# Graph layers: the source's part from bf16 one-hots and three bf16 parts, and the chunk's loads in the loop's tail

## The chip, the cores and the metric

The kernel runs on one core of a Trainium2 chip. Its metric is device microseconds of one execution. One profiled execution is read instruction by instruction.

## What is computed

Four networks on a graph of 3125 nodes and 103125 edges, each followed by a layer norm. The change is in the first, a message-passing network of four layers:

```
h = h @ W_in + b_in
def layer(hc, p):
    m = concatenate([hc[row], hc[col]], axis=1)
    m = silu(m @ w1 + b1)
    m = silu(m @ w2 + b2)
    agg = segment_sum(m, row, num_segments=N)
    z = silu(concatenate([hc, agg], axis=1) @ m1 + c1)
    return hc + z @ m2 + c2
```

Here `row` is the source of an edge and `col` its target, the message has 64 features and h has 128. Attention with equivariant factors, a second message-passing network over the edges sorted by target ("d"), and a degree-normalised convolution follow.

## The kernel before

A first part sorts the edges by source ("s") and by target and packs 832 tiles of 128 edges for either order. It also writes per-edge rows (`slots`), of which 28 columns are features that later networks use.

**The product of w1 is taken on nodes.** `m @ w1` is the sum of a source's part and a target's part. After every layer the node stage (L1607 on) forms both for all 25 blocks of 128 nodes: the source's part with the bias goes to `ptab` in SBUF (f32, L1702; before layer 0, L761), the target's part to `xr` in DRAM and, in `sq`, to SBUF. At turn 2 of a layer's loop DVE splits `sq` into three bf16 parts `qs3` whose sum is the f32 value (L1461 to L1464).

**The message loop** (`edge_messages`, L1236 on) makes 104 turns per layer, each of eight tiles. Every engine runs its own instruction stream, and a turn works on several groups of tiles at different stages: index i at turn i + 3 in the gather, i + 4 in the two silus, i + 5 in the sum. Turns 0 to 7 and 100 to 108 are written out, turns 8 to 99 are a hardware loop unrolled by four. Per turn:
- SP loads the keys of eight tiles into `kr` (L1257, two buffers).
- DVE compares them with the lane numbers into one-hots: `near_oht` in bf16 (L1387), `oht` in f32 (L1388), and for the sum `oh` (L1393).
- TensorE, in this order: transposes the last sum of parts (L1302), does the gather (`gather_p`, L1469), multiplies by w2 (L1328, L1330), sums messages by source into PSUM (L1339). The gather is the source's part of eight tiles, one matmul of 64 columns each (L1474 for the four "fetched" tiles, L1478 for the four "near" ones), and for the near tiles the target's part out of `qs3`, two bf16 matmuls of 192 columns each, a window of two blocks (L1481). Which block a matmul reads is a number in a register, loaded per turn (L1442, L1454).
- POOL fetches the target's part of the four fetched tiles from `xr` by indirect DMA (L1285).
- DVE adds the parts out of PSUM (L1403, L1409); ACT does the silus (L1356, L1368).

**The openings.** Extra work is hung into written-out turns. At a layer's start `chunk_first` reads the chunk of the last layer's loads into tables, PE turns it and ACT copies it. At turn 2 SP stores the turned chunk (`features_out_sp`, L1802) and loads weights; at turn 5 ACT issues the loads of the next chunk (`chunk_in_act`, L1756: two DMAs of 2 MB in pieces of 112 bytes) in layers 0 to 2. In the last layer SP loads the node list at turn 3 (`cuts_in_sp`), DVE works on it at turn 7, SP stores the result at turn 7.

A DMA that an engine issues stands in its instruction stream, and the next instruction of that engine waits until it is issued.

Of the kernel before, what the change touches and what calls it, by code (L numbers as in the profile page):

```python
# [52 lines left out]
AHEAD = 4  # L53
CH = 5
# [90 lines left out]
def build(nc, x_in, src_in, dst_in, ea16, ea64, ea9, L0_W_in, L0_b_in, L0_eW1, L0_eb1, L0_eW2, L0_eb2, L0_nW1,  # L145
# [3 lines left out]
    with ExitStack() as ctx:  # L149
# [47 lines left out]
        nullsb = sb("nullsb", [3, D], BF16)  # L197
# [58 lines left out]
        hcur = sb("hcur", [HID, CHN])  # L256
        ptab = sb("ptab", [P, NB * D])
# [68 lines left out]
        def edges_dve():  # L326
# [4 lines left out]
            dve.memset(nullsb[:], 0.0)  # L331
# [404 lines left out]
        def first_products():  # L736
# [7 lines left out]
            node_products(hT, w1)  # L744
# [5 lines left out]
        def node_products(of, wide):  # L750
# [7 lines left out]
            def products_dve():  # L758
                for i in range(NCH):
                    dve.wait_ge(product.sem, product.n + i + 1)  # L760
                    dve.tensor_tensor(  # L761
                        ptab[:, i * CH * D:(i + 1) * CH * D].rearrange("p (b f) -> p b f", f=D), out_of(i)[:, :, 0, :],
                        b1[:].unsqueeze(1).broadcast_to([P, CH, D]), ALU.add).then_inc(p_kept.sem, 1)
# [450 lines left out]
        oh = sb("oh", [P, W, P])  # L1214
        z1T = sb("z1T", [HID, CHN])
# [16 lines left out]
        turnedc = [chunks.enter_context(nc.sbuf_tensor(f"turnedc{j}", [GT * FD, CHUNK // GT * P], F32)) for j in range(2)]  # L1232
        qs3 = chunks.enter_context(nc.sbuf_tensor("qs3", [P, NB, 3, D], BF16))
        near_oht = chunks.enter_context(nc.sbuf_tensor("near_oht", [P, SPAN, NEAR * P], BF16))

        def edge_messages(o, numbers, local, feature=None, opening={}):  # L1236
# [13 lines left out]
            def messages_sp():  # L1250
                def turn(k):
                    if k.live(0):
# [7 lines left out]
                        if k.fixed and k.t == 3 and "nodes" in opening:  # L1260
                            opening["nodes"]()
                        if k.fixed and k.t == 7 and "later" in opening:
                            opening["later"]()
# [25 lines left out]
            def messages_pe():  # L1289
# [53 lines left out]
                for b in range(SUMS // 512, 8):  # L1343
                    pe.matmul(bank[b][:, :], onesb[:], nullsb[:].unsqueeze(1).broadcast_to([3, W, D]), start=True, stop=True)
                turns(pe, n, depth, lead, turn, AHEAD)

            def messages_act():
                def turn(k):
                    if k.fixed and k.t == 5 and "act" in opening:
                        opening["act"]()  # L1350
# [20 lines left out]
            def messages_dve():  # L1371
                def turn(k):
                    if k.fixed and k.t == 7 and "dve" in opening:
# [6 lines left out]
                    if k.live(3):  # L1380
# [7 lines left out]
                        dve.tensor_scalar(oht[:], kr[j][:, 0:W * P], lane[:, 0:1], None, ALU.is_equal).then_inc(oht_set.sem, 1)  # L1388
# [80 lines left out]
        def gather_p(bl, win):  # L1469

            for x in range(2):
                for t in (2 * x, 2 * x + 1):
                    at = x * 3 * 512 + 2 * 3 * D + t % 2 * D
                    pe.matmul(PS[:, at:at + D], oht[:, t * P:(t + 1) * P], ptab[:, bass.ds(bl[t] * D, D)],  # L1474
                              start=t % 2 == 0, stop=True, skip_group_check=True)
# [1253 lines left out]
```

## Time and profile before

| | us |
|---|---|
| median of 3 runs (lowest, highest) | 8578.16 (8568.17, 8592.06) |
| the profiled execution | 8557.68 |
| its span, first to last instruction | 8555.9 |
| the four graph layers | about 1560 to 4600 |

| engine | busy us | share of the span |
|---|---|---|
| PE (TensorE, matmuls) | 7204.9 | 84% |
| PEld (TensorE, weight loads) | 6026.9 | 70% |
| POOL | 5510.4 | 64% |
| DVE | 4525.5 | 53% |
| ACT | 2652.9 | 31% |

Busy time leaves out register, branch, semaphore and DMA-issuing instructions; the view by source line lists those of TensorE's sequencer as PEldq. PE and PEld are one engine's two sides and overlap. "issue" as the reason of an idle time means that the engine waited for nothing else that the profile shows. [...]

### The profile page before, as it was taken

What the parts mean: (1) busy time and instruction counts of PE and PEld (TensorE: products, weight loads), DVE (VectorE), ACT (ScalarE), POOL (GpSimd) and SP (SyncE); (2) the same over time, 40 slices, a digit from 0 to 9 for tenths busy, and PEclk for the clock granted to TensorE, in tenths of its full rate; (3) what the DMA queues carried; (4) which work ended last, traced back from release to release, by engine and by line L of the source; (5) the groups of instructions that cost most, each with busy time, mean ns of one, the idle gap of its engine ahead of it and who ended that gap; (6) DMA issues with size and microseconds to landing.
All of it is one profiled execution on the core that took longest, in us unless ns stands there. A gap on an engine that the chain in (4) does not pass through costs nothing. (4 is left out here: it accounts for less than half of the span.)

```text
span 8555.9 us, 163367 instructions
## 1 busy us (share of the span) xinstructions
PE 7204.9 (84%) x44009; PEld 6026.9 (70%) x44010; DVE 4525.5 (53%) x9563; ACT 2652.9 (31%) x4990; POOL 5510.4 (64%) x5115
## 2 busy tenths in 40 slices
PE   0588788899899979998998999999996364899998
PEld 0344444688689969888896788888885363888883
DVE  8734000366456636654664888888887482222221
ACT  3344444211111111121112555555553470111110
POOL 0366666577667746775776777777776566777760
PEclk9888888799899969996998999999998795666668
DMA  8544455522332342222223888888886351222234
GB/s 265 164 168 166 159 176 178 105 85 84 84 94 85 81 85 81 84 70 83 86 84 91 231 248 242 241 239 248 246 237 149 100 156 53 59 58 60 60 57 165
DMA packets 744010, 1156.07 MB, mean 135 GB/s; under 512 B 291673, under 2 KB 459461, under 8 KB 736125
## 3 DMA queue, kind: packets, MB, share of 16 engines
q1 hardware_dynamic: 315433, 688.82, 25.8%
q0 software_dynamic: 173312, 258.47, 12.7%
q10 hardware_dynamic: 255058, 206.29, 8.9%
q8 instruction: 98, 1.61, 0.1%
q14 instruction: 109, 0.89, 0.0%
HBM read 871.38 MB, written 281.63 MB: 135 GB/s over the span
## 5 line engine op out<-in xcount | busy, mean ns | idle before, releaser
L1285 POOL DMA_INDIRECT gx_l<-xr,gi_l x2496 | 2692.4, 1079 | 1265.4 <-issue 576.0
L2034 PE MATMUL psum<-cw,xa 128*128 128x256 f32 x6656 | 1523.5, 385 | 20.6 <-DVE xa L2120 16.0
L2034 PEld LDWEIGHTS psum<-cw,xa 128*128 128x128 f32 x6656 | 1251.4, 192 | 232.3 <-issue 70.7
L878 POOL DMA_INDIRECT ein<-edge_rows,edge_at x832 | 810.1, 974 | 723.2 <-DMA edge_rows<-rows_e 305.4
L1177 POOL DMA_INDIRECT counts<-pair_n,pair_at x832 | 905.4, 1088 | 341.6 <-issue 232.2
L2021 POOL DMA_INDIRECT gx<-xr,gi x832 | 891.9, 1072 | 338.9 <-issue 241.1
L2091 ACT COPY xT<-psum 32x512 f32<-32x512 f32 x1664 | 955.8, 574 | 353.3 <-PE psum L2059 336.2
L1403 DVE TENSOR_REDUCE pre_s_l<-psum 128x128 f32<-128x384 f32 x832 | 425.1, 552 | 1137.0 <-PE psum L1481 1137.0
L1368 ACT ACTIVATE msg_l<-psum 128x512 f32<-128x512 f32 x520 | 310.5, 597 | 2077.4 <-PE psum L1330 2077.4
L1356 ACT ACTIVATE h_l<-psum 128x512 f32<-128x512 f32 x520 | 310.4, 597 | 1248.3 <-PE psum L1302 1161.2
L1330 PE MATMUL psum<-w,h_l 128*128 128x128 f32 x4160 | 685.8, 315 | 0.0
L1330 PEld LDWEIGHTS psum<-w,h_l 128*128 128x128 f32 x4160 | 577.2, 215 | 137.0 <-issue 137.0
L1478 PE MATMUL psum<-ptab,oht 128*128 x3328 | 651.7, 279 | 0.0
L1481 PE MATMUL psum<-qs,near_oht 128*128 x3328 | 572.6, 256 | 0.0
L1339 PE MATMUL psum<-msg_l,oh 128*128 128x64 f32 x4160 | 560.1, 294 | 0.0
L1339 PE MATMUL psum<-msg_l,oh_b_l 128*128 128x64 f32 x4160 | 556.5, 293 | 0.0
L2120 DVE TENSOR_TENSOR xa<-xT,shb 128x512 f32<-128x512 f32 x832 | 536.7, 686 | 37.2 <-DVE sh_last L2150 14.8
L1339 PEld LDWEIGHTS psum<-msg_l,oh 128*128 128x128 f32 x4160 | 555.1, 215 | 0.0
L1339 PEld LDWEIGHTS psum<-msg_l,oh_b_l 128*128 128x128 f32 x4160 | 550.6, 213 | 0.0
L1478 PEld LDWEIGHTS psum<-ptab,oht 128*128 128x128 f32 x3328 | 535.8, 203 | 0.6
L1412 DVE TENSOR_TENSOR pre_s_l<-psum,gx_l 128x512 f32<-128x512 f32 x104 | 71.9, 692 | 871.8 <-PE psum L2568 660.2
L1474 PE MATMUL psum<-ptab,oht 128*128 x3328 | 502.5, 276 | 23.6 <-DVE oht L1388 22.2
(435 smaller groups left out, 11599.9 us busy)
## 6 DMA issues: line engine op xcount, KB each, us to landing
kr<-keyrow_s SPq DMA_DIRECT2D x416, 384.0 KB
slots<-eo SPq DMA_DIRECT2D x208, 568.0 KB, 2.9
wkv<-slots ACTq DMA_DIRECT2D x208, 568.0 KB
shb<-shT SPq DMA_DIRECT2D x1664, 64.0 KB
vtab<-kv ACTq DMA_DIRECT2D x208, 256.0 KB
v_in<-vtab SPq DMA_DIRECT2D x104, 512.0 KB, 3.5
counts<-zeros SPq DMA_DIRECT2D x25, 1600.0 KB, 7.0
gx_l<-xr,gi_l POOLq DMA_INDIRECT x2496, 2.4
```

The costliest lines, as they stand in the source:

```text
L878: e_loaded[j][t // PAIR].at(pool.indirect_dma_start(ein[j][:, t, :], None, erow, bass.IndirectOffsetOnAxis(ap=edge_at[:, i * EW + t:i * EW ...
L1177: counted_in[j].at(pool.indirect_dma_start(counts.rearrange("(n a) -> n a", a=1), bass.IndirectOffsetOnAxis(ap=pair_at[:, c:c + 1], axis=0 ...
L1285: pool.indirect_dma_start(gx[j][:, c_, :], None, xr, bass.IndirectOffsetOnAxis(ap=gi[j][:, c_:c_ + 1], axis=0)).then_inc(rows_in[j][h].sem ...
L1330: ins = pe.matmul(bank[2][:, q * P:(q + 1) * P], h1[:, q * P:(q + 1) * P], w2[:], start=False, stop=True, skip_group_check=True)
L1339: ins = pe.matmul(PS[:, bass.ds(summed_in[t] * D + SUMS, D)], ohs[j][:, t, :], msg[j][:, t * D:(t + 1) * D], start=False, stop=True, skip_ ...
L1474: pe.matmul(PS[:, at:at + D], oht[:, t * P:(t + 1) * P], ptab[:, bass.ds(bl[t] * D, D)], start=t % 2 == 0, stop=True, skip_group_check=True)
L1478: pe.matmul(PS[:, at:at + D], oht[:, (NEAR + t) * P:(NEAR + t + 1) * P], ptab[:, bass.ds(bl[NEAR + t] * D, D)], start=False, stop=True, sk ...
L1481: ins = pe.matmul(PS[:, at:at + 3 * D], near_oht[:, u, t * P:(t + 1) * P], qs3[:].rearrange("p b s f -> p (b s f)")[:, bass.ds((win[t] + u ...
L2021: pool.indirect_dma_start(gx2[r][:, t, :], None, xr2, bass.IndirectOffsetOnAxis(ap=gi1[j][:, t:t + 1], axis=0)).then_inc(rows_in1[r][h].se ...
L2034: ins = pe.matmul(bank[2 + p][:, t % 2 * OKV:(t % 2 + 1) * OKV], xa[j][:, c, t * P:(t + 1) * P], cw[:, c, :], start=c == 0, stop=c == KC - 1)
L2091: ins = act.copy(xT2[j][q * DQ:(q + 1) * DQ, h, :], bank[0][h * DQ:(h + 1) * DQ, :])
L2120: ins = dve.tensor_tensor(xa[j][:, c, :], xT2[j][:, c % 2, :], shb[j][:, c // 2, :], ALU.mult)
```

## The change

`ptab` becomes `ps3`, three bf16 parts per block side by side (hi, mid, low). A new helper `split_p` makes them on DVE in four steps, after each chunk of five blocks in the first products and in the node stages. For later networks `ptab` is a view of the same bytes. `oht` of the graph layers is written as bf16, into the first half of its bytes. In the gather a fetched tile takes three bf16 matmuls of 64 columns, one per part, that add up in PSUM; a near tile takes one bf16 matmul of 192 columns, and the three parts are added by the reduction that is there already. Openings move: the chunk's loads on ACT from turn 5 to turn 100, the node list on SP from turn 3 to 100, its stores from 7 to 103, DVE's work on it from 7 to 104. `nodes2` and `cut3` now lie in the chunk's buffers, `hcur` and `qk` in `oh`, and the zero matmuls read a zero corner of `w2`.

```diff
@@ -51,6 +51,7 @@
 AHEAD = 4
+LATE = 100
 CH = 5
@@ -253,8 +253,8 @@
         hT = sb("hT", [HID, NPAD])
-        hcur = sb("hcur", [HID, CHN])
-        ptab = sb("ptab", [P, NB * D])
+        ps3 = sb("ps3", [P, NB, 3, D], BF16)
+        ptab = ps3[:].rearrange("p b s f -> p (b s f)")[:, 0:2 * NB * D].bitcast(F32)
         qst = sb("qst", [P, CH, D])
@@ -741,13 +740,21 @@
             meet()
-            node_products(hT, w1)
+            node_products(hT, w1, in_parts=True)
             sp.wait_ge(w2_in.sem, w2_in.n)
...
 
-        def node_products(of, wide):
+        def split_p(i):
+
+            hi, mid, low = (ps3[:, i * CH:(i + 1) * CH, x, :] for x in range(3))
+            step(dve.tensor_copy(hi, qst[:]))
+            step(dve.tensor_tensor(qst[:], qst[:], hi, ALU.subtract))
+            step(dve.tensor_copy(mid, qst[:]))
+            step(dve.tensor_tensor(low, qst[:], mid, ALU.subtract))
+
+        def node_products(of, wide, in_parts=False):
 
@@ -758,9 +765,11 @@
                     dve.wait_ge(product.sem, product.n + i + 1)
-                    dve.tensor_tensor(
-                        ptab[:, i * CH * D:(i + 1) * CH * D].rearrange("p (b f) -> p b f", f=D), out_of(i)[:, :, 0, :],
-                        b1[:].unsqueeze(1).broadcast_to([P, CH, D]), ALU.add).then_inc(p_kept.sem, 1)
+                    to = qst[:] if in_parts else ptab[:, i * CH * D:(i + 1) * CH * D].rearrange("p (b f) -> p b f", f=D)
+                    dve.tensor_tensor(to, out_of(i)[:, :, 0, :], b1[:].unsqueeze(1).broadcast_to([P, CH, D]), ALU.add).then_inc(p_kept.sem, 1)
+                    if in_parts:
+                        dve.wait_ge(p_kept.sem, p_kept.n + i + 1)
+                        split_p(i)
 
@@ -1212,6 +1221,7 @@
         oh = sb("oh", [P, W, P])
+        hcur = oh[:].rearrange("p w q -> p (w q)")[:, 0:CHN]
         z1T = sb("z1T", [HID, CHN])
@@ -1230,6 +1240,7 @@
         turnedc = [chunks.enter_context(nc.sbuf_tensor(f"turnedc{j}", [GT * FD, CHUNK // GT * P], F32)) for j in range(2)]
+        ohtb = oht[:, 0:W * P // 2].bitcast(BF16)
         qs3 = chunks.enter_context(nc.sbuf_tensor("qs3", [P, NB, 3, D], BF16))
@@ -1257,9 +1268,9 @@
                             opening["sp"]()
-                        if k.fixed and k.t == 3 and "nodes" in opening:
+                        if k.fixed and k.t == LATE and "nodes" in opening:
                             opening["nodes"]()
-                        if k.fixed and k.t == 7 and "later" in opening:
+                        if k.fixed and k.t == LATE + 3 and "later" in opening:
                             opening["later"]()
@@ -1341,12 +1352,12 @@
                 for b in range(SUMS // 512, 8):
-                    pe.matmul(bank[b][:, :], onesb[:], nullsb[:].unsqueeze(1).broadcast_to([3, W, D]), start=True, stop=True)
+                    pe.matmul(bank[b][:, :], onesb[:], w2[0:3, D:D + D // 2].bitcast(BF16).unsqueeze(1).broadcast_to([3, W, D]), start=True, stop=True)
                 turns(pe, n, depth, lead, turn, AHEAD)
...
                 def turn(k):
-                    if k.fixed and k.t == 5 and "act" in opening:
+                    if k.fixed and k.t == LATE and "act" in opening:
                         opening["act"]()
@@ -1370,7 +1381,7 @@
                 def turn(k):
-                    if k.fixed and k.t == 7 and "dve" in opening:
+                    if k.fixed and k.t == LATE + 4 and "dve" in opening:
                         opening["dve"]()
@@ -1385,7 +1396,7 @@
                                 dve.tensor_scalar(near_oht[:, u, :], kr[j][:, W * P:keys_w], of[:, 0:1], None, ALU.is_equal)
-                        dve.tensor_scalar(oht[:], kr[j][:, 0:W * P], lane[:, 0:1], None, ALU.is_equal).then_inc(oht_set.sem, 1)
+                        dve.tensor_scalar(ohtb if near else oht[:], kr[j][:, 0:W * P], lane[:, 0:1], None, ALU.is_equal).then_inc(oht_set.sem, 1)
                     if k.live(5):
@@ -1468,14 +1479,16 @@
 
+            p_parts = ps3[:].rearrange("p b s f -> p (b s f)")
             for x in range(2):
...
                     at = x * 3 * 512 + 2 * 3 * D + t % 2 * D
-                    pe.matmul(PS[:, at:at + D], oht[:, t * P:(t + 1) * P], ptab[:, bass.ds(bl[t] * D, D)],
-                              start=t % 2 == 0, stop=True, skip_group_check=True)
+                    for part in range(3):
+                        pe.matmul(PS[:, at:at + D], ohtb[:, t * P:(t + 1) * P], p_parts[:, bass.ds(bl[t] * (3 * D) + part * D, D)],
+                                  start=t % 2 == 0 and part == 0, stop=True, skip_group_check=True)
                 for t in (2 * x, 2 * x + 1):
                     at = x * 3 * 512 + t % 2 * 3 * D
-                    pe.matmul(PS[:, at:at + D], oht[:, (NEAR + t) * P:(NEAR + t + 1) * P], ptab[:, bass.ds(bl[NEAR + t] * D, D)],
+                    pe.matmul(PS[:, at:at + 3 * D], ohtb[:, (NEAR + t) * P:(NEAR + t + 1) * P], p_parts[:, bass.ds(bl[NEAR + t] * (3 * D), 3 * D)],
                               start=False, stop=True, skip_group_check=True)
@@ -1489,14 +1502,16 @@
         cuts = ctx.enter_context(ExitStack())
-        nodes2 = cuts.enter_context(nc.sbuf_tensor("nodes2", [P, PC + 1], F32))
+        nodes2 = chunk[0][:].rearrange("p t r -> p (t r)")[:, 0:PC + 1]
         edges2 = cuts.enter_context(nc.sbuf_tensor("edges2", [P, 2], F32))
         edgerow = cuts.enter_context(nc.sbuf_tensor("edgerow", [1, 3, KQ], F32))
-        cut3 = cuts.enter_context(nc.sbuf_tensor("cut3", [P, 3, PC], BF16))
+        cut3 = chunk[1][:].rearrange("p t r -> p (t r)")[:, 0:3 * PC // 2].bitcast(BF16).rearrange("p (x n) -> p x n", x=3)
         cut_in, cut_set, cut_out, link_set = sig("cut_in"), sig("cut_set"), sig("cut_out"), sig("link_set")
...
             sp.wait_ge(features_out.sem, features_out.n)
+            sp.wait_ge(rows_out.sem, rows_out.n)
+            sp.wait_ge(chunk_read.sem, chunk_read.n)
             sp.wait_ge(first_node.sem, first_node.n)
@@ -1699,8 +1714,9 @@
                     dve.wait_ge(formed.sem, formed.n + i + 1)
-                    dve.tensor_tensor(ptab[:, i * CH * D:(i + 1) * CH * D].rearrange("p (b f) -> p b f", f=D), next_ps[:, :, 0, :],
-                                      b1[:].unsqueeze(1).broadcast_to([P, CH, D]), ALU.add).then_inc(p_kept.sem, 1)
+                    dve.tensor_tensor(qst[:], next_ps[:, :, 0, :], b1[:].unsqueeze(1).broadcast_to([P, CH, D]), ALU.add).then_inc(p_kept.sem, 1)
+                    dve.wait_ge(p_kept.sem, p_kept.n + i + 1)
+                    split_p(i)
 
@@ -1969,7 +1985,7 @@
         kv = [t2(f"kv{j}", [P, GT, OKV]) for j in range(2)]
-        qk = t2("qk", [P, GT, H * HD])
+        qk = oh[:, 0:GT, :]
         att = [t2(f"att{j}", [P, GT * H]) for j in range(2)]
...
```

## Rows read from the trace of the kernel before

**Rows 1.** Stretches: microseconds, busy PE, PEld, DVE, ACT, POOL, PEclk, DMA share, GB/s
```profile
1640.00:2250.00 610.00, 592.82 (x5214) 549.19 (x5214) 382.33 (x883) 117.62 (x197) 435.93 (x389) 1.00 0.30 83
...
3120.00:3180.00 60.00, 60.00 (x286) 55.41 (x286) 21.99 (x54) 6.39 (x11) 25.76 (x21) 0.50 0.26 55
3180.00:3780.00 600.00, 586.25 (x4971) 543.14 (x4970) 362.32 (x836) 111.84 (x188) 415.94 (x371) 0.96 0.29 81
```

**Rows 2.** The page's granted clock, in tenths, over 40 equal slices
```profile
PEclk9888888799899969996998999999998795666668
```

**Rows 3.** Groups by line in 1900 to 2200: busy us, mean ns, idle before
```profile
L1285 POOL DMA_INDIRECT gx_l<-xr,gi_l x194 | 215.5, 1111 | 86.1 <-issue 46.2 <-DVE gi_l L1377 32.5 <-DMA gx_l<-xr,gi_l 7.3
...
L1403 DVE TENSOR_REDUCE pre_s_l<-psum 128x128 f32<-128x384 f32 x98 | 50.1, 552 | 114.1 <-PE psum L1481 114.1
...
L1481 PEld LDWEIGHTS psum<-qs,near_oht 128*128 128x128 bf16 x385 | 40.3, 125 | 0.0
...
L1387 DVE TENSOR_SCALAR near_oht<-kr,lane 128x512 bf16<-128x512 bf16 x48 | 16.6, 346 | 0.0
```

**Rows 4.** By source line, 2015.7 to 2022: min/median/max ns, first to last start us
```profile
L1300 PEldq EVENT_SEMAPHORE  x2: 51/51/51, 2015.8 to 2021.8; - x2
...
L1474 PEldq FUSED_REGOPS  x4: 46/46/46, 2016.1 to 2017.3; - x4
...
L1327 PEldq EVENT_SEMAPHORE  x1: 51/51/51, 2018.2 to 2018.2; - x1
...
L1339 PEldq FUSED_REGOPS  x8: 55/55/60, 2018.5 to 2019.7; - x8
...
L1442 PEldq TENSOR_LOAD <-blk_s x3: 587/591/592, 2015.1 to 2021.2; - x3
```

**Rows 5.** By source line, whole execution: L1474
```profile
L1474 PEld LDWEIGHTS psum<-ptab,oht x3328: 186/192/338, 1573.9 to 4559.7; 128*128 128x128 f32 x196
...
L1474 PEldq FUSED_REGOPS  x1664: 46/46/51, 1573.8 to 4559.1; - x185
```

**Rows 6.** By source line, 3181.3 to 3186.5, at granted clock 0.50
```profile
L1474 PEldq FUSED_REGOPS  x4: 46/48/51, 3181.9 to 3183.2; - x4
```

**Rows 7.** Timeline of the weight loads of a gather: start us, us, what
```profile
2016.27 0.53 PEld L1474 LDWEIGHTS psum<-ptab,oht 128*128 128x128 f32 x4
2016.71 0.30 PEld L1478 LDWEIGHTS psum<-ptab,oht 128*128 128x128 f32 x2
2016.88 0.21 PEld L1481 LDWEIGHTS psum<-qs,near_oht 128*128 128x128 bf16 x2
2017.08 0.30 PEld L1478 LDWEIGHTS psum<-ptab,oht 128*128 128x128 f32 x2
```

**Rows 8.** Timeline of DVE: a node stage, and a step of the parts
```profile
2276.79 0.88 DVE L1698 SCALAR_TENSOR_TENSOR hT<-psum,c,hT 128x640 f32<-128x640 f32 x1 [3.53 <-PE psum L1636]
...
2302.65 1.83 DVE L1462 TENSOR_TENSOR sq<-sq,qs 128x1600 f32<-128x1600 f32 x1
```

**Rows 9.** Timeline of ACT at the heads of layers 0, 1 and 3
```profile
1589.52 18.16 ACTq L1763 DMA_DIRECT2D chunk<-slots  x2
1607.79 0.60 ACT L1356 ACTIVATE h_l<-psum 128x512 f32<-128x512 f32 x1 [18.08 <-issue]
...
2341.06 20.60 ACTq L1763 DMA_DIRECT2D chunk<-slots  x2
...
2380.41 0.60 ACT L1356 ACTIVATE h_l<-psum 128x512 f32<-128x512 f32 x1 [3.56 <-PE psum L1302]
...
3902.44 0.60 ACT L1356 ACTIVATE h_l<-psum 128x512 f32<-128x512 f32 x1 [3.56 <-PE psum L1302]
```

**Rows 10.** Timeline of SP's queue at the heads of layers 1 and 3
```profile
2310.85 0.34 SPq L1808 DMA_DIRECT2D slot_rows<-chunk  x1
...
2351.28 67.26 SPq L1257 DMA_DIRECT2D kr<-keyrow_s  x10
...
3846.57 0.34 SPq L1808 DMA_DIRECT2D slot_rows<-chunk  x1
```

More of the change, by code:

```diff
@@ L196, in build @@
         onesb = sb("onesb", [3, P], BF16)
-        nullsb = sb("nullsb", [3, D], BF16)
         no_node = sb("no_node", [1, 1])
@@ L330, in edges_dve @@
             dve.memset(onesb[:], 1.0)
-            dve.memset(nullsb[:], 0.0)
             emptied.at(dve.memset(no_node[:], -2.0))
```

## Prediction, made before the changed kernel had run

> **What bounds the kernel now.** The stretch view comes first [rows 1]. [...] ACT ran 197 instructions there, two per turn: 98.5 turns, 6.2 us each. Layer 1 to 3 read alike once their clock is at 1.00. Then the groups by line [rows 3] and TensorE's own instruction stream, which no busy share shows: its address instructions (FUSED_REGOPS), register loads and semaphore waits, in the view by source line [rows 4]. One turn, from one wait of L1300 (2015.8) to the next (2021.8, 6.0 us), reads: addresses of the gather from 2016.1, wait L1327 at 2018.2, addresses of L1339 2018.5 to 2019.7, register loads to 2021.8 (the last starts at 2021.2 and takes 0.59). There is hardly a gap. [...] L1339's eight addresses should take 8 x 0.13 = 1.05 us and take 1.4 to the next instruction. [...]
>
> **The gather in the sequencer.** Each matmul call whose address comes from a register costs one address instruction, whatever its number of passes: L1474 has 1664 of them for 3328 f32 weight loads [rows 5]. The 16 of one gather (L1474 4, L1478 4, L1481 8) go from 2016.1 to the wait at 2018.2: 2.1 us, 0.13 us each [rows 4]. [...] The change turns four f32 calls of 64 columns into 12 bf16 calls, each with an address of its own (block x 192 + part x 64), and four f32 calls into four bf16 calls of 192 columns. From 16 addressed matmuls they become 24: 8 x 0.13 = **+1.05 us** per turn. [...]
>
> **The gather in the array.** Four f32 passes take 2016.27 to 2016.71, 0.11 us each; a near tile (two f32 passes, two bf16 matmuls of 192 columns) 2016.71 to 2017.08, 0.37 us, the bf16 pair 0.20 of it [rows 7]. [...] A bf16 matmul of 64 columns stands in no row. From above it is the 0.10 us of 192 columns. From below: a bf16 weight load lasts 125 ns and an f32 one 192 [rows 3, 5], which scales 0.11 to 0.07, and I go down to 0.05. Twelve take 0.6 to 1.2 us where eight passes take 0.9. [...] **The array gains 0.5 us, but the sequencer needs 24 x 0.13 = 3.15 us for the same stretch**, so it sets the turn: 6.0 + 1.05 - 0.35 (slack) = 6.7 us, +0.7 on this one; I take +0.65 as the mean over the loop's turns, as those with a branch have some array time to give back. At clock 1.00 and ahead of the tails there are 352 turns (92, 92, 84, 84 of the 104 of each layer): **352 x 0.65 = +229 us**. With 0.35 to 0.75 it is +123 to +264.
>
> **Half-clock turns.** Layer 2 runs all of 3120 to 3180 at 0.50: ACT x11, 5.5 turns, 11 us each, bound by the array; the next 600 us, at 0.96, hold 48 us more of it [rows 1]. That is 10 turns, as many in layer 3, one each in layers 0 and 1: 22. The gather there falls from 4.7 to 3.3 us (twice the array's times, and never under the sequencer's 3.15): 22 x -1.4 = **-31 us**.
>
> **DVE and POOL in the loop.** L1388 writes bf16 and should come near twice the 345 ns of the 512-column bf16 store less one start: 0.5 us for 0.84. DVE waits 114.1 us in 48 turns, 2.4 us a turn, for the end of the gather [rows 3], so this is cover: worth nothing, and nothing is lost if the price stays. POOL's four gathers take 4 x (1.11 + 0.24 of issue) = 5.4 us [rows 3], under 6.7.
>
> **The three parts on DVE.** Four steps on 320 columns a chunk. On 1600 columns one takes 1.83 us [rows 8]; a fifth is 0.37, with a start 0.5: 1.5 to 2 us a chunk. In the node stage DVE idles 3.5 us before each h [rows 8]: hidden, and the last one lies beside the stores to xr. In the first products nothing covers it: +3 us (0 to 8). The zero matmuls keep their size, the aliases add no instruction, the two new waits of SP were met long before turn 100: 0.
>
> **The chunk's loads.** Issuing the two DMAs occupies ACT for 18.16 us in layer 0 and 20.60 in layer 1, ahead of a silu for which PE waits [rows 9]. Layer 0's second silu comes right behind it; without it one ordinary turn stands there: -18. In layer 1 the keys of turn 3 are queued on SP behind 40 us of stores (2310.85 to 2351.28), and they are late next. Layer 3, which loads no chunk, shows that head: fourth silu 55.9 us after SP's first store (3846.57, 3902.44), in layer 1 69.6 us (2310.85, 2380.41) [rows 9, 10]. -14 each for layers 1 and 2: together **-46 us** (-30 to -60). In the tail the same issue stands ahead of silu 96: 18 to 20 us, less some 1.6 that ACT would wait: 3 x 17.5 = **+52 us**. The data has 8 turns and the node stage, over 80 us, to land: hidden. On SP three key loads queue behind the node list's seven DMAs and are still two turns early; the node list's move takes 6 us from layer 3's head and puts 3 on its tail: -3.
>
> **The clock in the tail.** After stalls of this kind at the heads PE came back at 0.50, for a turn or two in layers 0 and 1 and for some 110 us in layers 2 and 3 [rows 1]. The tails must show the same: up to 7 turns at 9.7 us where 6.0 stood, +26, or two of them, +8: **+50 us** for three (12 to 80), +9 for node stages that begin slow, +4 for layer 3's seven tail turns.
>
> **Sum:** 229 - 31 + 3 - 46 + 52 - 3 + 50 + 9 + 4 = +267. On the profiled execution, 8557.7 us with a span of 8555.9, that is 8825; the runs' median is 20 us above it: 8578 + 267 = **8845 us**, own range 8770 to 8930.
>
> **Rivals.**
> (a) *The array stays the bound: faster.* If the parts' addresses cost nothing, a turn is the larger of array 5.5 and sequencer 5.65 us: -0.5 x 352 = -176, and with the other terms -176 - 31 + 3 - 46 + 52 - 3 + 50 + 9 - 4 = -146: **8432 us**. For it: the array is 97% busy and loses passes. Against: rows 4 to 6. It holds if 8 more matmuls need less than 0.35 us of sequencer. 10%.
> [...]
> (b) *The clock falls inside the loop: much slower.* The last message loop, on layer "d", lies at 5 and 6 tenths of full clock in the page's slices [rows 2], though TensorE is counted busy; the graph layers' loops hold 1.00 once they have it. With the sequencer as bound the array pauses in each gather. Half of the 352 turns at 9.7 for 6.85 is +500: **9345 us**. Against: the pauses are short and spread. It decides from the first fall in mid-loop. 12%.
> (c) *Shorter steps, or more slack:* the gather comes out even and only the moved loads count: 267 - 229 = +38: **8616 us**. 4%.
> That the change would not do what it says (the DVE store stays slow) moves nothing.
>
> **How the numbers follow.** Forecast 74%, (a) 10%, (b) 12%, (c) 4%. The range takes the forecast's own, (c), and of (b) falls over up to a fifth of the turns (+200): 8610 to 9060; outside lie (a) and most of (b). About 0.3% (26 us) can be told from no change: faster 10%, same 3%, slower 87%.
>
> **What would show it.** Right: 4992 address instructions for the fetched matmuls where 1664 stood; 3.1 us from the gather's first address to the next wait; 6.6 to 6.9 us from silu to silu at clock 1.00; TensorE idle by "issue" inside the gather; ACT's issue of 18 us before silu 96 and half clock behind it; a fourth silu near 56 us in the head. Wrong: turns under 6.2 us at full clock (a), 0.50 in mid-loop (b). The weakest terms are the 0.35 us of slack and the length of the half-clock phases.

## The result, and where the time went

The changed kernel takes **8895 us** (median of four runs, 8865 to 8951) against 8578 (four runs, 8568 to 8592): ratio 1.039, 95% interval 1.033 to 1.044. It is slower, 50 us above the forecast and inside the range. Ratios here and below compare a kernel with runs of the kernel before made beside it and leave out runs more than 1.5% above the fastest of their kernel, while medians are of all runs. All below is read in its profiled execution: 8871.2 us, span 8869.4, which is 313.5 us more than the span before. Line numbers have moved: L1474 is L1487 now, L1478 L1491, L1481 L1494, L1300 L1311, L1302 L1313, L1327 L1338, L1330 L1341, L1339 L1350, L1442 L1453, ACT's silus L1356 and L1368 are L1367 and L1379, its chunk loads L1763 are L1779.

First the granted clock, a share of full speed, over the page's 40 slices, as [rows 2].

```profile
PEclk9888888999899988988998899999998695565668
```

Then stretches, with the columns of [rows 1]: the loop of layer 0, the later loop of layer 1, and inside it one group of seven turns and the one turn behind it.

```profile
1660.00:2140.00 480.00, 466.62 (x3688) 384.33 (x3686) 245.43 (x624) 83.01 (x139) 331.02 (x280) 1.00 0.26 76
...
2500.00:3080.00 580.00, 562.74 (x4240) 471.24 (x4239) 283.60 (x720) 95.28 (x161) 380.41 (x321) 0.91 0.24 72
...
2704.50:2752.70 48.20, 46.48 (x374) 38.77 (x371) 24.80 (x63) 8.37 (x15) 31.76 (x27) 0.98 0.25 72
2752.70:2762.90 10.20, 10.20 (x60) 8.73 (x60) 3.54 (x9) 1.57 (x3) 6.10 (x6) 0.58 0.24 67
```

At clock 1.00 ACT runs 139 instructions in 480 us, two a turn: **6.9 us a turn**, where [rows 1] gave 6.2. PE is still called busy for 97% of it, yet its weight loads are busy for 80% and not 90%: the array has slack now, and "busy" does not show it. The last two rows are new. Layer 1 reads 0.91 as a whole, since one turn in eight takes 9.8 us at or near 0.50; no such single turn stands in a mid-loop of before.

The changed gather by source line, as [rows 4] (one turn) and [rows 5] (whole execution, first row):

```profile
L1487 PEldq FUSED_REGOPS  x4992: 46/46/51, 1585.3 to 4840.9; - x200
...
L1311 PEldq EVENT_SEMAPHORE  x1: 51/51/51, 1997.8 to 1997.8; - x1
...
L1487 PEldq FUSED_REGOPS  x12: 46/46/46, 1998.1 to 2000.3; - x12
...
L1494 PEldq FUSED_REGOPS  x8: 46/53/60, 1999.0 to 2001.1; - x8
...
L1338 PEldq EVENT_SEMAPHORE  x1: 51/51/51, 2001.2 to 2001.2; - x1
...
L1350 PEldq FUSED_REGOPS  x8: 55/55/60, 2001.5 to 2002.5; - x8
```

From the first address (1998.1) to the next wait (2001.2) are **3.1 us** for 24 addresses, 0.13 each, where 16 took 2.1. L1350's eight, which took 1.2 us from first to last in [rows 4], take 1.0. The timeline of weight loads (columns as [rows 7]) shows the array following the sequencer:

```profile
1999.79 0.72 PEld L1487 LDWEIGHTS psum<-ps,oht 128*128 128x128 bf16 x6
2000.53 0.10 PEld L1491 LDWEIGHTS psum<-ps,oht 128*128 128x128 bf16 x1
2000.66 0.26 PEld L1494 LDWEIGHTS psum<-qs,near_oht 128*128 128x128 bf16 x2
```

Six loads start within 0.62 us, 0.125 apart, though one lasts 0.096. ACT's timeline shows the head of layer 1 and then its tail (columns as [rows 9]):

```profile
2402.58 0.60 ACT L1367 ACTIVATE h_l<-psum 128x512 f32<-128x512 f32 x1 [4.25 <-PE psum L1313]
2423.05 0.60 ACT L1379 ACTIVATE msg_l<-psum 128x512 f32<-128x512 f32 x1 [19.86 <-PE psum L1341]
...
2434.21 0.60 ACT L1367 ACTIVATE h_l<-psum 128x512 f32<-128x512 f32 x1 [2.23 <-PE psum L1313]
2438.63 0.60 ACT L1379 ACTIVATE msg_l<-psum 128x512 f32<-128x512 f32 x1 [3.83 <-PE psum L1341]
2441.07 0.60 ACT L1367 ACTIVATE h_l<-psum 128x512 f32<-128x512 f32 x1 [1.84 <-PE psum L1313]
...
3097.91 17.10 ACTq L1779 DMA_DIRECT2D chunk<-slots  x2
3115.11 0.60 ACT L1367 ACTIVATE h_l<-psum 128x512 f32<-128x512 f32 x1 [16.87 <-issue]
3118.48 0.60 ACT L1379 ACTIVATE msg_l<-psum 128x512 f32<-128x512 f32 x1 [2.77 <-PE psum L1341]
3122.64 0.60 ACT L1367 ACTIVATE h_l<-psum 128x512 f32<-128x512 f32 x1 [3.56 <-PE psum L1313]
3127.20 0.60 ACT L1379 ACTIVATE msg_l<-psum 128x512 f32<-128x512 f32 x1 [3.96 <-PE psum L1341]
3129.38 0.60 ACT L1367 ACTIVATE h_l<-psum 128x512 f32<-128x512 f32 x1 [1.58 <-PE psum L1313]
```

The issue of 17.1 us stands ahead of silu 96, as forecast. What was not: the second turn behind it already takes 6.74 us (3122.64 to 3129.38). In the head, too, the second turn behind the stall takes 6.86 us (2434.21 to 2441.07), where before 11.1 us stood.

The starts of the 104 first silus of a layer (ACT's timeline) give 103 gaps. Summed for the first 8 (head), the next 87 (middle) and the last 8 (tail), in us:

| | head | middle | tail | all four layers against before |
|---|---|---|---|---|
| before, layers 0, 1, 2, 3 | 80, 95, 116, 105 | 542, 540, 559, 559 | 47 each | |
| after, layers 0, 1, 2, 3 | 55, 78, 78, 78 | 601, 631, 639, 633 | 69, 69, 70, 60 | -105, +305, +78 |
| e9_dummy_columns | 56, 77, 78, 78 | 601, 606, 606, 607 | 71, 71, 72, 56 | -107, +221, +81 |
| e12_pieces_dummies | 56, 76, 77, 73 | 601, 606, 606, 607 | 53, 53, 53, 60 | -113, +221, +30 |

After is +278 in the layers. The node stages between them give -7, all ahead of layer 0's first silu +10, all behind layer 3's last +32: 313 us.

### The profile page after: what moved, and what is told of

It reads as the page before. It is cut to its first block and busy times, and to the rows that moved or that the text cites. A ratio compares the mean times of both kernels' runs of the same rounds, so it can differ in the third digit from the quotient of the medians.

```text
span 8869.4 us, 166795 instructions
## 1 busy us (share of the span) xinstructions
PE 7525.9 (85%) x44009; PEld 6048.2 (68%) x44010; DVE 4427.6 (50%) x9642; ACT 2656.5 (30%) x4990; POOL 5594.9 (63%) x5115
## 5 line engine op out<-in xcount | busy, mean ns | idle before, releaser
L1296 POOL DMA_INDIRECT gx_l<-xr,gi_l x2496 | 2788.0, 1117 | 1471.9 <-DVE gi_l L1388 716.5
L1379 ACT ACTIVATE msg_l<-psum 128x512 f32<-128x512 f32 x520 | 310.6, 597 | 2338.3 <-PE psum L1341 2338.3
L1341 PE MATMUL psum<-w,h_l 128*128 128x128 f32 x4160 | 714.6, 324 | 0.0
L1341 PEld LDWEIGHTS psum<-w,h_l 128*128 128x128 f32 x4160 | 602.9, 223 | 143.6 <-issue 143.6
L1367 ACT ACTIVATE h_l<-psum 128x512 f32<-128x512 f32 x520 | 310.6, 597 | 1298.1 <-PE psum L1313 1245.7
L1494 PE MATMUL psum<-qs,near_oht 128*128 x3328 | 681.8, 272 | 0.1
L1487 PE MATMUL psum<-ps,oht 128*128 x4992 | 615.2, 206 | 52.0 <-DVE oht L1399 50.6
L1350 PE MATMUL psum<-msg_l,oh_b_l 128*128 128x64 f32 x4160 | 615.1, 313 | 0.0
L1350 PEld LDWEIGHTS psum<-msg_l,oh_b_l 128*128 128x128 f32 x4160 | 611.3, 233 | 0.0
L1487 PEld LDWEIGHTS psum<-ps,oht 128*128 128x128 bf16 x4992 | 470.4, 101 | 175.4 <-issue 56.5
L1350 PE MATMUL psum<-msg_l,oh 128*128 128x64 f32 x4160 | 551.0, 291 | 0.0
L1350 PEld LDWEIGHTS psum<-msg_l,oh 128*128 128x128 f32 x4160 | 545.4, 212 | 0.0
L1102 PE MATMUL psum<-kvw,ehid 128*128 128x256 f32 x1664 | 512.2, 461 | 0.0
```

The lines of the kernel that those rows point to most:

```text
L1102: ins = pe.matmul(PS[:, lo * 512 + t * OKV:lo * 512 + (t + 1) * OKV], ehid[j][:, t * P:(t + 1) * P], kvw2[:], start=False, stop=True, skip ...
L1296: pool.indirect_dma_start(gx[j][:, c_, :], None, xr, bass.IndirectOffsetOnAxis(ap=gi[j][:, c_:c_ + 1], axis=0)).then_inc(rows_in[j][h].sem ...
L1341: ins = pe.matmul(bank[2][:, q * P:(q + 1) * P], h1[:, q * P:(q + 1) * P], w2[:], start=False, stop=True, skip_group_check=True)
L1350: ins = pe.matmul(PS[:, bass.ds(summed_in[t] * D + SUMS, D)], ohs[j][:, t, :], msg[j][:, t * D:(t + 1) * D], start=False, stop=True, skip_ ...
L1487: pe.matmul(PS[:, at:at + D], ohtb[:, t * P:(t + 1) * P], p_parts[:, bass.ds(bl[t] * (3 * D) + part * D, D)], start=t % 2 == 0 and part == ...
L1494: ins = pe.matmul(PS[:, at:at + 3 * D], near_oht[:, u, t * P:(t + 1) * P], qs3[:].rearrange("p b s f -> p (b s f)")[:, bass.ds((win[t] + u ...
```

## Experiments: is it the addresses?

The rival said that the array stays the bound. **e1_fixed_parts** keeps all 24 matmuls and takes eight addresses away; **e2_one_part** takes the matmuls away too; **e6_low_fixed** takes four.

The first two lines below are e1's edit, the next two e6's, the last two e2's.

```diff
-p_parts[:, bass.ds(bl[t] * (3 * D) + part * D, D)],
+p_parts[:, bass.ds(bl[t] * (3 * D), D)] if part == 0 else p_parts[:, part * D:(part + 1) * D],
...
-p_parts[:, bass.ds(bl[t] * (3 * D) + part * D, D)],
+p_parts[:, bass.ds(bl[t] * (3 * D) + part * D, D)] if part < 2 else p_parts[:, part * D:(part + 1) * D],
...
-                    for part in range(3):
+                    for part in range(1):
```

> The changed kernel, but the second and third part of a fetched tile are read from a fixed block, so the gather has 24 matmuls and only 16 addresses (its output is not the reference's there). Sequencer theory (the address instruction sets the pace): the gather's sequencer time falls from 3.1 back to some 2.2 us, the turn at full clock from 6.77 to 5.7 to 6.0 us, the whole to 8430 to 8530 us. Rival (the 24 matmuls themselves cost it, in the array or by their dispatch): the turn stays at 6.8 us, the whole at 8860 to 8900 us.

> The changed kernel with the first part only for fetched tiles (the two smaller parts are left out of the sum): 16 matmuls, 16 addresses. Sequencer theory: as e1_fixed_parts, within 40 us, because the sequencer with 16 addresses is the bound in both: 8400 to 8500 us. If the matmuls cost the time and not their addresses, this one is fast (8450 us) while e1_fixed_parts stays near 8890.

> The changed kernel with only the third part of a fetched tile read from a fixed block: 24 matmuls, 20 addresses (the output is not the reference's there). Sequencer theory: halfway, 4 x 0.13 = 0.5 us less per turn than the changed kernel, a turn of 6.25 us at full clock, 8630 to 8720 us. Rival (matmul count): no change from 8895.

Measured: e1 8415 us, ratio to the kernel before 0.980 (0.972 to 0.989); e2 8421, 0.983 (0.975 to 0.992); e6 8620, 1.006 (1.001 to 1.010). The fetched matmuls' addresses and the loop of layer 0, in e1:

```profile
L1487 PEld LDWEIGHTS psum<-ps,oht x4992: 95/98/152, 1586.2 to 4362.4; 128*128 128x128 bf16 x200
...
L1487 PEldq FUSED_REGOPS  x1664: 46/46/51, 1586.1 to 4362.3; - x185
...
1660.00:2140.00 480.00, 457.67 (x4284) 391.46 (x4283) 293.38 (x724) 96.16 (x161) 366.91 (x331) 1.00 0.30 89
```

In e2:

```profile
1660.00:2140.00 480.00, 462.98 (x3677) 387.69 (x3677) 295.75 (x737) 97.77 (x164) 357.88 (x333) 1.00 0.31 89
```

In e6:

```profile
L1487 PEldq FUSED_REGOPS  x3328: 46/46/51, 1582.0 to 4556.7; - x196
...
1660.00:2140.00 480.00, 464.27 (x3984) 390.43 (x3985) 271.86 (x679) 89.59 (x150) 337.38 (x304) 1.00 0.28 82
```

The middle of layer 1 (87 gaps) is 516 us with 16 addresses, 560 with 20, 606 with 24 (e9's, as the changed kernel's holds the clock's falls): 0.51 and 0.53 us a turn for four addresses, **0.13 us each**. Eight matmuls more at fixed addresses cost nothing (e1 and e2 both 516). The rival (a) is out. As the line is straight down to 16 addresses, the sequencer is the bound there too, at 5.93 us a turn; before took 6.21, so its slack was 0.28 us. e1 and e6 came out 15 and 10 us under what was expected of them. The middles of e1, e2 and e6 hold none of the changed kernel's single turns at half clock.

**e9_dummy_columns** was made for the clock, and closes this question from the other side as well.

```diff
         def gather_p(bl, win):
 
             p_parts = ps3[:].rearrange("p b s f -> p (b s f)")
+            for _ in range(2):
+                pe.matmul(bank[0][:, :], near_oht[:, 0, 0:P], qs3[:].rearrange("p b s f -> p (b s f)")[:, 0:512], start=True, stop=True)
```

> The changed kernel with two more bf16 matmuls of 512 columns at a fixed address ahead of each gather, into a bank that the gather then overwrites. They give the array 0.43 us more of work in a turn, while the sequencer, which sets the turn, reads no address for them. This tests why the clock falls inside the loops of layers 1 and 3 of the changed kernel (10.2 us at granted clock 0.50 in every 58 us, and one turn of 9.8 us there). Theory: the array pauses in each gather while it waits for addresses, and the falls go with the thinner work: with the dummies the falls are fewer or gone, the turns at granted clock 1.00 stay at 6.8 to 6.9 us, and the time is up to 80 us lower than the changed kernel's. Rival 1: the falls have another cause (they stay, and the time is the changed kernel's or up to 40 us more). Rival 2: the dummies wait for a bank or delay the first address: each turn 0.2 to 0.4 us longer, +80 to +150 us.

Measured: 8797 us, ratio 1.021 (1.014 to 1.028). Its rows for the stretches of layers 0 and 1:

```profile
1660.00:2140.00 480.00, 462.36 (x3756) 377.37 (x3825) 246.57 (x626) 83.56 (x140) 330.80 (x278) 1.00 0.25 76
...
2500.00:3100.00 600.00, 561.75 (x4514) 458.91 (x4598) 297.52 (x756) 100.08 (x168) 399.91 (x338) 0.99 0.30 79
```

1024 more columns a turn change the turn at clock 1.00 by nothing (140 instructions for 139), and the falls in mid-loop are gone: 0.99 for 0.91. The table prices the falls at 305 - 221 = **84 us**; the two kernels' ratios, 1.039 and 1.021, have intervals that don't overlap. So TensorE does more and the kernel gets faster. That more columns end the falls is shown; why they came with 24 addresses in layers 1 to 3, and neither in layer 0 nor with 20 addresses, stays open.

## Experiments: the chunk's loads, and the clock behind a stall

**e3_chunk_at_5** puts only ACT's loads back into the changed kernel's head, **e4_only_chunk_late** puts only them into the tail of the kernel before.

```diff
-                    if k.fixed and k.t == LATE and "act" in opening:
+                    if k.fixed and k.t == 5 and "act" in opening:
```

> The changed kernel with one line undone: ACT issues the chunk's two loads at turn 5 again and not at turn 100 (layer 3's node list stays late). This prices the move by itself, with the long gather. Theory 1, by my prediction's terms: the heads of layers 0 to 2 get 18 + 14 + 14 us back, the tails lose 3 x 17.5 us and the half clock put behind them (50 us): faster than the changed kernel by some 55 us, near 8840 us. Theory 2, by the trace of the changed kernel, where no half clock stands behind the stall in the tail and the long half-clock phases at the heads of layers 2 and 3 are gone: the heads lose 46 us and these two phases come back at 45 us each, the tails gain 48: slower than the changed kernel by some 90 us, near 8985 us, with two phases of about 110 us at granted clock 0.50 behind the heads of layers 2 and 3. Rival: the clock at the heads does not depend on the loads, the two kernels agree within 0.4%.

> The kernel before with one line changed: ACT issues the chunk's loads at turn 100 and not at turn 5; the gather stays in f32. Theory 1, by my prediction's terms: -46 us at the heads, +52 at the tails, +50 of half clock behind them: 8578 + 56 = 8634 us. Theory 2: -46, +48, no half clock behind the tails, and the half-clock phases at the heads of layers 2 and 3 gone (-90 us): about 8490 us. Rival: the phases stay where they are, as TensorE draws near its limit there whatever the head does: 8580 us. In all three the turns at granted clock 1.00 keep their 6.1 us, and the gap ahead of silu 96 is near 22 us.

e3: 8869 us, ratio 1.032 (1.024 to 1.039), which can't be told from the changed kernel's 1.039. Against it the heads are 42 us longer (+19, +12, +11), the tails 48 shorter: the move is worth next to nothing, not the 55 us of theory 1, as no half clock stood in the changed kernel's tails that could go. And no long half-clock phase comes back at the heads of layers 2 and 3, so **theory 2 fell**: it isn't the loads' place that took them away. The 120 us behind the stall at the head of layer 2, in the kernel before and in e3 (whose 0.86 is that of single turns, as in mid-loop):

```profile
3120.00:3240.00 120.00, 119.97 (x631) 111.39 (x631) 45.87 (x108) 14.33 (x24) 56.94 (x46) 0.56 0.22 55
```

```profile
3259.00:3379.00 120.00, 115.36 (x843) 97.59 (x844) 53.09 (x135) 19.70 (x33) 73.08 (x62) 0.86 0.41 85
```

e4: 8642 us, ratio 1.001 (0.996 to 1.006). Theory 2 (8490) is out here too. Theory 1 (8634, a ratio of 1.0065) lies just above the interval and the rival (8580, 1.000) inside it, while the medians of all runs are 30 us apart (8642 and 8612): the time doesn't decide between them. The trace has signs of both: long phases stand at the heads of layers 1, 2 and 3 though the loads are late, as the rival had it, and half-clock turns behind the stalls in the tails, as theory 1 had it. The profiled execution was a long one (8689 us), so these rows, of the tail of layer 0 and the head of layer 1, are no price; they show what a phase looks like with the f32 gather:

```profile
2232.00:2282.00 50.00, 49.22 (x233) 45.34 (x234) 15.69 (x31) 5.38 (x9) 38.42 (x36) 0.50 0.12 20
...
2350.00:2470.00 120.00, 99.31 (x491) 91.48 (x490) 37.68 (x90) 11.30 (x19) 53.40 (x47) 0.53 0.26 75
```

Behind the stall in the tail of layer 0 stand six turns of 11.1 us, in layers 1 and 2 one each (10.0 and 11.1): the half-clock tail of my forecast exists, with the gather that the change removes. **e10_before_late_dummies** adds e9's two matmuls to e4.

> e4_only_chunk_late (f32 gather, chunk loads at turn 100) with the two bf16 matmuls of 512 columns of e9_dummy_columns ahead of each gather. One look, for the clock behind the stalls: in e4_only_chunk_late the turns behind them stay at granted clock 0.50 for 7 to 13 turns of 11.1 us in layers 1 to 3. Theory 1: more columns for the array bring the clock back earlier here as they keep it up in e9_dummy_columns: phases of a turn or two, while each turn at 1.00 is 0.43 us longer, as the array is the bound here: 352 x 0.43 = +150 us, less some 100 us of phases. Rival: what keeps the clock down is the f32 passes themselves: the phases stay as long as in e4_only_chunk_late, with turns of 12 us, and the time is some 190 us above it.

It takes 8739 us in the one execution. The loop of layer 0, and the head of layer 1:

```profile
1660.00:2140.00 480.00, 469.94 (x3999) 425.95 (x3998) 278.58 (x656) 87.17 (x146) 326.54 (x291) 1.00 0.27 79
...
2358.00:2480.00 122.00, 99.12 (x779) 89.33 (x777) 53.66 (x126) 16.72 (x28) 73.66 (x67) 0.86 0.33 96
```

Here the same two matmuls do cost: 87 middle gaps take 577 us for 540, **0.43 us a turn**, where in the changed kernel they cost none. That is the plainest sign that the bound moved from the array to the sequencer. And the clock is back behind the stall at once (0.86 for 0.53, 28 ACT instructions for 19). The f32 passes by themselves don't hold it down. Over the four layers the middles are 80 us longer than e4's and the heads and tails 80 shorter; theory 1 had +50 for this, and the rival, with +190 and unchanged phases, is out. One execution gives no price for the whole.

**e5_near_only** keeps f32 and one address for the fetched tiles and uses bf16 parts only where they need no further address, for the near tiles. **e7_near_chunk_at_5** is the same with the loads in the head, **e8_near_pieces** with the loads cut into eight, one behind the first silu of each tail turn (the last two lines).

```diff
-                    for part in range(3):
-                        pe.matmul(PS[:, at:at + D], ohtb[:, t * P:(t + 1) * P], p_parts[:, bass.ds(bl[t] * (3 * D) + part * D, D)],
+                    pe.matmul(PS[:, at:at + D], oht[:, t * P:(t + 1) * P], ptab[:, bass.ds(bl[t] * D, D)],
...
+                    if k.fixed and LATE <= k.t < LATE + 8 and "act" in opening:
+                        opening["act"](k.t - LATE)
```

> A version made from the finding: fetched tiles keep one f32 matmul out of an f32 table, near tiles use the bf16 parts (one matmul of 192 columns). 16 addresses as before, and the array sheds 0.3 to 0.5 us per turn. The parts of layer 0 are made in one go at turn 2 (+7 us once), of later layers in the node stage. Sequencer theory: the turn is 5.65 to 5.8 us at full clock where before had 6.0, with the chunk's loads late as in the change: 8400 to 8480 us, faster than both. If the array's near tiles don't get cheaper: 6.0 us a turn and about 8600 us.

> e5_near_only with ACT's loads of the chunk back at turn 5: of the whole change only the bf16 parts for the near tiles (and what they need) is left in the messages' loop. What is asked: do the half-clock phases of 110 us at the heads of layers 2 and 3 go with the f32 passes of the near tiles, or with the loads' new place? Theory 1 (the passes): no such phase in any layer, heads 18 + 11 + 11 us longer than in e5_near_only as in e3_chunk_at_5, tails 48 us shorter: e5_near_only less 8, ratio to the kernel before near 0.983. Theory 2 (the loads' place): the two phases stand at the heads of layers 2 and 3 again, 2 x 45 us: ratio near 0.994. Turns at granted clock 1.00 as in e5_near_only, 5.73 us and 6.4 us.

> The version with f32 for the fetched tiles and bf16 parts for the near ones (e5_near_only), with the chunk's loads for the next layer cut into eight DMAs, of which ACT issues one in each of the turns 100 to 107 behind the turn's first silu, where it would wait some 3 us for TensorE anyway. Theory: what costs in the tail is only that ACT's issue of both loads stands in one piece ahead of a silu; an issue of an eighth takes 2.3 us and fits the idle time. The gap of 22 us ahead of silu 96 goes, three times 16 us: e5_near_only less 48, about 8400 us. Rival: an issue costs some 9 us whatever its size (a start per DMA), so that eight take 70 us in place of 18: each of eight turns gets 4 to 6 us longer, e5_near_only plus 3 x 25 = 8520 us.

Ratios: e5 0.984 (0.976 to 0.992), 8449 us; e7 0.981 (0.973 to 0.990), 8407 us; e8 **0.973** (0.966 to 0.980), 8367 us. All three beat both kernels. Their 87 middle gaps take 516 us, as e1's. e7 has no long phase either: with the near tiles in bf16 they are gone wherever the loads stand, theory 1, and the move is worth nothing measurable. The 120 us behind the stall at the head of layer 2, in e7:

```profile
3043.00:3163.00 120.00, 115.24 (x972) 104.39 (x971) 74.13 (x190) 23.86 (x40) 84.26 (x74) 0.97 0.43 95
```

In e8 the gap ahead of silu 96 is gone, and the three tails are 57 us shorter than in e5. ACT's timeline there (its second silu is L1377, its chunk loads L1793):

```profile
2871.93 0.38 ACTq L1793 DMA_DIRECT2D chunk<-slots  x1
...
2888.53 2.63 ACTq L1793 DMA_DIRECT2D chunk<-slots  x1
...
2894.08 4.45 ACTq L1793 DMA_DIRECT2D chunk<-slots  x1
2898.63 0.60 ACT L1377 ACTIVATE msg_l<-psum 128x512 f32<-128x512 f32 x1 [3.96 <-issue]
```

**e12_pieces_dummies** is e9 with e8's pieces; **e13_d_dummies** is e8 with two like dummies in the gather of the last message loop.

> The changed kernel with both of the costs that are not the addresses' taken out: the two dummy matmuls of e9_dummy_columns against the falls of the clock in mid-loop, and the chunk's loads in eight pieces behind a silu each, as in e8_near_pieces. If the account of the change is right, what is left against the kernel before is the addresses (352 turns x 0.65 = 229 us), less the heads and their half-clock phases (some 46 + 90 us), plus the first products and the node stages: 8578 + 229 - 136 + 30 = 8700 us; by the runs, e9_dummy_columns less 3 x 16 us = 8750 us. Rival: pieces and dummies get in each other's way in the tail and nothing is gained against e9_dummy_columns: 8797 us.

> e8_near_pieces (the fastest version so far) with two dummy bf16 matmuls of 512 columns ahead of each gather of the last message loop, the one on layer d, which reads f32 and which no other run has touched. In e8_near_pieces 66 of its 103 turns last about 13.1 us at granted clock 0.50 and 37 about 7.5 us at 1.00. Theory, from e9_dummy_columns and e10_before_late_dummies (more columns in a turn keep the clock up): the phases at 0.50 go but for the first turns, the others get 0.43 us longer: -60 x 5.5 + 100 x 0.43 = -290 us, about 8080 us. Rival: these phases come from pauses that the dummies do not fill (this loop waits for its gathers from memory, POOL is busy 0.7 of it), the share of 0.50 stays, and each turn costs 0.43 to 0.86 us more: 8430 us.

e12: 8772 us, ratio 1.019 (1.013 to 1.025). Its tails are 51 us shorter than e9's (table) and no turn in a middle is disturbed, but its median is only 25 us lower and the intervals overlap. The trace says where the rest went: the three node stages, from a layer's last silu to the next layer's first, take 223.3 us for 194.6, 29 more. At the start of a layer TensorE turns the chunk, and the kernel has it wait there for the chunk's loads. Layer 1, in e9 and then in e12:

```profile
2363.13 9.11 PE L1809 MATMUL psum<-ident,chunk 128*112 128x128 f32 x57 [3.75 <-PEq L171]
```

```profile
2348.11 9.64 PE L1811 MATMUL psum<-ident,chunk 128*112 128x128 f32 x70 [13.97 <-PEq L171]
```

The last piece is issued seven turns later than the whole was, and TensorE is idle for 14.0 us ahead of the first of these matmuls where it was for 3.8. In e8 it is the same: 57 us less in the tails, 27 more in the node stages (231.5 us for e5's 204.1). So cutting the loads up gains some 20 to 30 us, not 50; both runs' forecasts had left the next layer's start out. Of the 82 us between the medians of e5 and e8 the layers hold 35, and the last loop, whose code is the same in both, 41 (1128 us for 1169).

e13: 8336 us, ratio 0.967 (0.960 to 0.974), not to be told from e8's 0.973; neither 8080 nor 8430. The last loop in e8, then in e13:

```profile
7000.00:7600.00 600.00, 542.75 (x2931) 500.09 (x2931) 138.91 (x216) 79.77 (x163) 446.05 (x448) 0.64 0.27 70
```

```profile
7000.00:7600.00 600.00, 492.37 (x2903) 439.89 (x2903) 132.65 (x214) 75.52 (x155) 437.45 (x446) 0.71 0.26 68
```

The clock rises from 0.64 to 0.71 only, and a turn at 0.50 takes 13.8 us for 13.1. Of the loop's 103 turns 39 are longer than 11 us, for 62 in e8, and it takes 1099 us from first to last silu for 1128; in the 13 kernels that leave its code alone it took 1120 to 1184. So the dummies do lift the clock here, but in about a third of those turns only; what holds it down in the others stays open.

## Why the prediction was right, and where not

- **Sequencer, +0.65 us a turn: right in mechanism, a little small.** 0.13 us an address held, and the pace hardly depends on the clock: L1474's first and last address, nine steps apart, stand 1.3 us from each other at 0.50 [rows 6] and 1.2 at 1.00 [rows 4]. No run shows the 0.35 us of slack, my estimate from L1339's 1.4 us for 1.05; the runs give 0.28 (6.21 less 5.93). The middles grew by 59 us in layer 0 and, by e9, 66 in layer 1: 0.68 and 0.76 a turn. For 4 x 87 turns that is 257 us (59 + 3 x 66), where the forecast had 229 for 352. 4992 address instructions, 3.1 us a gather and 6.9 us a turn came as written, but "6.6 to 6.9" misses every fourth turn, which takes 7.5. By e1, e6 and e9 a matmul with an address costs 0.13 us (middles of layer 1 of 516, 560 and 606 us with 16, 20 and 24 addresses), and by e1 and e2, both 516, eight more at fixed addresses cost nothing.
- **Array, -0.5 us if it were the bound: never tested alone,** since at 16 addresses the sequencer still sets 5.93. No run shows the 0.5 us, nor the 5.5 us of rival (a) and the 3.3 us at half clock that go with it. What the traces show: a near tile of the kernel before starts 0.37 us after the one ahead of it at 1.00 [rows 7] and 0.75 at 0.50 (3184.24, 3184.99); in the changed kernel at clock 0.50 half a gather takes the array 1.28 us (2762.24 to 2763.52 in the timeline of matmuls), so a whole one some 2.6. The gain that is left, 0.28 us a turn, is what e5, e7 and e8 take.
- **Half-clock turns, -31 us: mis-sized.** I let 22 turns stay at 0.50 and get 1.4 us shorter. They went to 1.00. Eight of them stand in the middles of layers 2 and 3 (559 less 541 us, twice: 36), 14 in the heads (gaps of 10.1 to 11.6 us, less 6.2 each: 68). Together -104.
- **Heads, -46 us: right.** -105 in the table, of which 68 are those turns; with +17 for the longer turns among the first eight of four layers, -54 is left.
- **ACT's issue in the tail, +52 us: right.** Gaps of 22.9, 21.8 and 22.6 us and one of 7.5 behind each, less two turns of 6.9: +48. e8 and e12 take it away, and pay about half of it back at the next layers' starts: the landing that the prediction called hidden is hidden in the changed kernel, but not once the last piece leaves at turn 107.
- **Clock in the tail, +50 us: the step that failed.** It was read from stalls of the kernel before ("the tails must show the same") and carried over to a kernel whose gather is another. The tails are +78: 48 for the stall, 21 for longer turns, 9 left, 7 of them in layer 3. e4 shows such turns with the old gather, six, one and one in its three tails, about the three that I took; e10, in its one execution, has none with a little more work for the array. Behind the stalls of the kernels with the near tiles in bf16 no trace has more than three such turns in a row, where before has ten and nine at the heads of layers 2 and 3 and e4 ten, eight and eleven.
- **Rival (b), falls in mid-loop: it came, in small.** It was given 12%, with its price worked out for half of all turns; it was 35 single turns of 9.8 us in layers 1 to 3, +84 us. The sum left it out, the range held it.
- **First products, +3; node stages, +9; layer 3, +4 and -3: small, as forecast.** The stage behind the first products starts 4.9 us later (0.9 in e5, which has no split there), the node stages are 7 us shorter, not 9 longer. The move of layer 3's node list was not tried by itself.
- **Not in the sum: the last message loop, +26 of the +32 us behind the layers.** Its code is the same and its turns are as many; only the clock differs. As its 1120 us in the kernel before are the shortest and its 1146 in the changed one lie within the 1120 to 1184 of the 13 kernels with this code, nothing shows that the 26 us are a cost of the change. For before, then after:

```profile
7220.00:8340.00 1120.00, 1014.95 (x5573) 935.79 (x5573) 260.77 (x405) 147.90 (x305) 826.24 (x828) 0.66 0.27 64
```

```profile
7500.00:8640.00 1140.00, 1048.27 (x5574) 967.10 (x5573) 261.34 (x405) 148.06 (x305) 822.69 (x820) 0.63 0.26 62
```

So 8845 for 8895 is partly luck. Against the sum stand +84 and +32 that it left out, and +66 on the longer turns (257 in the middles, 17 in the heads, 21 in the tails, for 229); the half-clock turns give -73, the clock in the tail -49, the node stages -16, and the rest +2: together the 46 us between 267 and 313.

## What to carry to other kernels

Before splitting an f32 matmul with a register address into bf16 ones, count addresses, not passes. Here the two f32 passes of L1474 had one address instruction (1664 for 3328 weight loads [rows 5]), while each bf16 matmul had its own: L1481's in the kernel before (3328 for 3328), and those put in place of L1474's (4992 for 4992 in L1487). The eight more of a turn cost 0.76 us (606 us for 540 in the middle of layer 1, e9 and before), while eight more matmuls at fixed addresses cost nothing (516 us in e1 and in e2). Where one address covered all three parts, as for the near tiles of e5, e7 and e8, the split paid: ratios of 0.984, 0.981 and 0.973. Moving the two loads in one piece (17.1 us of ACT's queue) from the head of the loop to its tail moved the stall and gained nothing that can be told (1.039, and 1.032 with the loads at the head in e3). Cut up and put one by one into ACT's idle time they took 57 us off the tails in e8, but the last piece went out later, and the node stages, where the data was needed, grew by 27. An earlier start was not tried.

## What the runs showed of the chip

- Work that is not needed can pay: 1024 dummy columns a turn lifted the granted clock of layer 1's loop from 0.91 to 0.99 and took 84 us off. In e10's one execution, behind the stall at the head of layer 1, the clock was 0.86 where e4 had 0.53, and in the last message loop it rose only from 0.64 (e8) to 0.71 (e13).
- TensorE counted as busy 97% of a stretch says little of either clock or bound: it stood so at 6.2 us a turn bound by the array, at 6.9 bound by the sequencer, and in the fallen turn (10.20 of 10.20 us at 0.58).
- The four runs of the changed kernel scatter by 86 us, and their granted clock goes with it: 8865 us at 0.864, 8871 at 0.861, 8919 at 0.847, 8951 at 0.839.
- An eighth of the chunk's load occupies ACT's queue for 0.4 us while it is one of the first three. From the fourth on it takes 2.6 to 6.1 us in e8; in e12, whose turns are 1 us longer, the seventh takes about 1 and the eighth 0.4 again. In one piece the two loads took 17.1 in layer 1 of the changed kernel.
